# One block for the first expert layer and the recurrence, and another order in the opening of the attention: a four-stage layer on one Trainium2 core

## The chip, the cores and the metric

The kernel runs on 1 core of one Trainium2 chip. The metric is the device time of one execution in microseconds (us). Engines are named as in the profile: PE (TensorE), DVE (VectorE), ACT (ScalarE), POOL (GpSimd), SP (SyncE, which here only issues transfers). A profile is taken of one execution; its rows name lines of the kernel before as L12.

## What is computed

Eight sequences of 512 tokens with 128 features pass four residual stages, each on the layer-normalised tokens, all in float32:

```
x = x + attention(layernorm(x))      # linear attention with a quadratic feature map, and a 64-wide window
x = x + experts(layernorm(x))        # router: best of 8 experts, silu(x w1a) * (x w1g) @ w2, times its probability
x = x + recurrence(layernorm(x))     # k, v, r = (x*mix + previous*(1-mix)) W ; decaying sums of exp(k), exp(k) v
x = x + experts(layernorm(x))        # the same weights again
```

In the recurrence out = sigmoid(r) * (sum of exp(k) v) / (sum of exp(k) + 1e-8) @ Wo, where each channel's sums decay by exp(-exp(time_decay)) a token.

## The kernel before, in words

The program is a row of blocks: attention, route 1, experts 1, recurrence, route 2, experts 2. A block holds one instruction stream for each engine; engines wait for each other by semaphores, and a block ends when all engines have drained.

**Attention** (`build_attention`). One list of jobs, written by `plan()`, is walked by every engine in the same order; each engine does its part of a job and skips the rest, so an engine waits in order. A batch is one sequence. Its jobs: `turn` (transposes the normalised tokens `hn` into `hT`), three `proj` (query, feature key, key; each result is split in three bfloat16 parts: ACT copies the first, DVE makes the rest in L552 to L555), `v`, 16 `unit`s with two halves each (scores on PE, L620 or L634; weights on ACT, L487 or L491; causal mask on POOL, L429; three units later the sums on PE, L668), eight `max` (window scores on PE, L642 and L649; DVE reduces them, L591) and one `negmax` (the maxima, split by DVE and taken through memory into the query rows that units 12 to 15 need). Scores lie in six PSUM banks: half-units use banks 0 to 3, a `max` takes banks 4 and 5 together, and the side jobs (`turn`, `proj`, `v`, `negmax`) take 4 and 5 in turn. In steady batches the `proj` jobs of batch b+2, `v` of b+1 and, from unit 8 on, `max` of b+1 run inside batch b. Batch 0 has nothing ahead of it: `plan()` puts `turn` of batch 2 behind unit 1, its first two `proj` behind unit 3, its third and `v` of batch 1 behind unit 5, and the eight `max` of batch 0 between unit 2 and unit 7, `negmax` behind unit 8 (`late`, L132 to L160).

SP issues the attention's transfers in one order of its own: it stores the parts of a batch, waits for them, and loads them back as rows of `k2s` (feature keys), `qs` (queries) and `ks` (keys). For batches 0 and 1 (L340 to L363) each load waits for the one ahead: the first heads of `k2s` and `qs`, then `ks`, the rest of `qs`, the rest of `k2s`, the stores of batch 1, then `k2s`, `qs`, `ks` of batch 1, and behind them the loop over batches, which begins with `negmax(0)`. Before unit 0 PE runs 44 matmuls of the identity (L726), and `q_first` and `k2_first` are waited for behind them.

Constants have to be filled: `ks[0]`, `ks[1]` with ones (DVE, L529 and L564, before the statistics of batch 0 and behind `proj` of batch 1), `vpad[0]` (DVE, L559, with the last `proj` of batch 0) and `vpad[1]` (POOL, L408, behind `maskq`, L400 to L407).

**Route** (`build_route`) normalises all tokens, computes the expert of each and sorts them into 39 slots of 128 tokens of one expert. SP stores X for the gathers (L873), in route 1 loads the experts' weights (L878, L879: 6 MB), and when `pmax` is there stores `xn` (L882) and waits for all (L887).

**Experts** (`build_experts`). POOL gathers a slot's tokens by an indirect transfer (L1066) and scatters the results (L1077); ACT and DVE copy the slot's w1 halves (L1092, L1121), PE transposes the tokens (L1148) and multiplies (L1155, L1166). At the end POOL waits for the last eight scatters; then all engines drain and meet, POOL clears the semaphores, and they meet again.

**Recurrence** (`build_rwkv`). SP loads X back from memory, a batch at a time (L1246). ACT issues nine loads of weights (L1296 to L1300) and computes three small exponentials (L1302 to L1304), PE transposes the four weights (L1392), DVE makes mixed copies of them (L1440 to L1448) and then goes on to the statistics of batches 0 to 3 (L1418). POOL makes scales, ACT normalises, PE turns and multiplies, and so on for each batch.

## Time and profile before

| | us |
|---|---|
| three runs: median (lowest to highest) | 894.75 (890.19 to 895.49) |
| profiled execution, its time | 888.22 |
| profiled execution, span from first to last instruction | 886.50 |
| mean granted TensorE clock in it | 0.894 of full |

Busy shares of the span: PE 80%, DVE 55%, ACT 46%, POOL 45%. The span is the time from the first to the last instruction on the core; 1.72 us of the execution's time lie around it. A busy PE is not a PE at its peak, since matmuls are pipelined and their ends are modelled. In a row of the timeline, the bracket tells how long the engine had been idle before and what ended that; "SPq", "POOLq" and the like are an engine's own queue (issues, drains, branches).

### The profile page before, as it was taken

To read this page: it belongs to the slowest core of one execution; us is meant where nothing else is said; L and a number is where in the kernel's file an instruction comes from. 1 tells how busy PE (TensorE), PEld (TensorE's weight loads), DVE (VectorE), ACT (ScalarE), POOL (GpSimd) and SP (SyncE) were. 2 spreads that over 40 slices of the span, in tenths; PEclk is the share of its full clock that TensorE was granted. 3 is DMA by queue.
4 is the path that set the end of the run, shared out by engine and by line. 5 is a ranking of instruction groups with operands and counts; after the bars stand their busy time and mean duration, and the time that the engine had idled before them with its cause. 6 is when DMAs were issued, how large, how long until landed. Compare 5 with 4: busy or idle time off the path is not lost. (4 is left out here: it accounts for less than half of the span.)

```text
span 886.5 us, 23524 instructions
## 1 busy us (share of the span) xinstructions
PE 711.8 (80%) x9087; PEld 498.5 (56%) x9087; DVE 490.3 (55%) x1110; ACT 410.4 (46%) x593; POOL 402.4 (45%) x638
## 2 busy tenths in 40 slices
PE   5577899999998989995719999951998472999994
PEld 3223545454545455544719999940444371999994
DVE  7864556455555553506574555523599657455552
ACT  2254677767776767781113333312575111333331
POOL 2865252515252425242135666622596413566652
PEclk9797999999999999998558999985899655999997
DMA  6693444434343432003982222204000326222220
GB/s 181 142 208 119 92 137 86 137 73 144 81 142 81 142 75 41 8 3 60 276 151 66 64 66 68 64 19 107 1 0 1 59 37 112 60 65 63 66 62 2
DMA packets 67243, 74.50 MB, mean 84 GB/s; under 512 B 10811, under 2 KB 59581, under 8 KB 65024
## 3 DMA queue, kind: packets, MB, share of 16 engines
q1 hardware_dynamic: 59600, 57.80, 28.2%
q0 software_dynamic: 6240, 14.93, 6.2%
q8 instruction: 76, 1.25, 0.6%
q10 hardware_dynamic: 1296, 0.27, 0.2%
q14 instruction: 31, 0.25, 0.1%
HBM read 40.63 MB, written 32.80 MB: 83 GB/s over the span
## 5 line engine op out<-in xcount | busy, mean ns | idle before, releaser
L487 ACT ACTIVATE prob<-scores 128x768 f32<-128x768 f32 (+1 forms) x192 | 165.1, 882 | 73.6 <-PE scores L620 72.7
L429 POOL TENSOR_SCALAR_AFFINE_SELECT prob<-prob 128x256 f32<-128x256 f32 x256 | 100.5, 408 | 197.2 <-ACT prob L487 195.6
L1155 PE MATMUL ffn_up<-ffn_xTs,ffn_w1c 128*128 128x128 f32 x1248 | 156.5, 279 | 1.0 <-DVE ffn_xTs L1126 1.0
L1155 PEld LDWEIGHTS ffn_up<-ffn_xTs,ffn_w1c 128*128 128x128 f32 x1248 | 149.7, 196 | 1.5 <-issue 1.5
L668 PE MATMUL acc<-prob,vpad 128*32 128x64 f32 (+4 forms) x3072 | 131.2, 298 | 11.4 <-issue 11.4
L1101 ACT ACTIVATE ffn_sa<-ffn_up 128x512 f32<-128x512 f32 x78 | 46.6, 597 | 156.5 <-PE ffn_up L1155 156.5
L591 DVE TENSOR_REDUCE mx<-scores 128x8 f32<-128x1024 f32 x64 | 78.3, 1223 | 70.4 <-PE scores L649 70.4
L1166 PE MATMUL ffn_y_ps<-w2s,ffn_hgT 128*128 x624 | 90.0, 287 | 4.0 <-DVE ffn_hgT L1137 2.0
L1066 POOL DMA_INDIRECT ffn_xt<-ffn_xn_dram,tokens x78 | 76.2, 977 | 36.4 <-issue 23.2
L1166 PEld LDWEIGHTS ffn_y_ps<-w2s,ffn_hgT 128*128 128x128 f32 x624 | 75.6, 191 | 21.6 <-issue 21.5
L1137 DVE TENSOR_TENSOR ffn_hgT<-ffn_up,ffn_sa 128x512 f32<-128x512 f32 x78 | 53.9, 691 | 44.0 <-PE ffn_up L1155 44.0
L668 PEld LDWEIGHTS acc<-prob,vpad 128*32 128x32 f32 x3072 | 55.5, 110 | 40.1 <-issue 30.6
L491 ACT ACTIVATE prob<-scores 128x1024 f32<-128x1024 f32 x64 | 65.1, 1023 | 27.7 <-PE scores L634 26.0
L620 PE MATMUL scores<-qs,k2s 48*128 48x256 bf16 (+3 forms) x512 | 69.1, 310 | 5.0 <-ACT prob L487 3.7
L1111 DVE SCALAR_TENSOR_TENSOR ffn_yo<-ffn_y_ps,ffn_xt 128x128 f32<-128x128 f32 x78 | 27.4, 351 | 69.7 <-PE ffn_y_ps L1166 69.7
L620 PEld LDWEIGHTS scores<-qs,k2s 48*128 48x128 bf16 x512 | 20.4, 94 | 66.5 <-issue 59.9
L1077 POOL DMA_INDIRECT out_dram<-ffn_yo,tokens x39 | 39.4, 1011 | 40.1 <-issue 24.0
L1077 POOL DMA_INDIRECT x_dram<-ffn_yo,tokens x39 | 39.3, 1008 | 40.2 <-issue 23.4
L1092 ACT ACTIVATE ffn_w1c<-w1s 128x512 f32 x78 | 48.3, 622 | 19.0 <-PEq L825 18.7
L642 PE MATMUL scores<-maskq,identb 64*64 64x512 bf16 x256 | 27.3, 408 | 14.2 <-DVE mx L591 3.4
L522 DVE COPY sums_sb<-acc 128x512 f32<-128x512 f32 x32 | 22.1, 690 | 27.8 <-PE acc L668 26.7
L1121 DVE COPY ffn_w1c<-w1s 128x512 f32 x78 | 33.8, 433 | 3.8 <-PEq L825 3.1
(213 smaller groups left out, 1105.3 us busy)
## 6 DMA issues: line engine op xcount, KB each, us to landing
parts_dram<-parts SPq DMA_DIRECT2D x40, 256.0 KB, 2.9
ks<-parts_dram SPq DMA_DIRECT2D x16, 384.0 KB, 4.6
k2s<-parts_dram SPq DMA_DIRECT2D x14, 384.0 KB, 4.7
qs<-parts_dram SPq DMA_DIRECT2D x14, 384.0 KB, 4.6
parts_dram<-parts SPq DMA_DIRECT2D x40, 128.0 KB, 3.0
ffn_xn_dram<-xn SPq DMA_DIRECT2D x8, 516.0 KB, 11.7
ffn_xn_dram<-X SPq DMA_DIRECT2D x8, 512.0 KB, 11.1
w1s<-in_L_ffn_w_dram SPq DMA_DIRECT2D x8, 512.0 KB, 7.4
```

The lines of the kernel that those rows point to most:

```text
L429: sel = nc.gpsimd.affine_select(out=m, in_=m, compare_op=ALU.is_ge, fill=0.0, base=0, pattern=[[0, 2], [1, P]], channel_multiplier=-1)
L487: nc.scalar.activation(prob[:, n % RP, a, :].rearrange("p (h n) -> p h n", h=2)[:, :, 0:w], sc[:, slot:slot + 2, 0:w], ACT.Square, bias=1. ...
L491: nc.scalar.activation(prob[:, n % RP, a, :], wide(slot), ACT.Exp, scale=float(HD) ** -0.5)\
L591: V.tensor_reduce(mx[:, u, :, n, :], sc[:, slot:slot + 2, :].rearrange("p h (w k) -> p h w k", k=P), AX.X, ALU.max, negate=True).then_inc( ...
L620: mm = nc.tensor.matmul(sc[:, slot + hh, col:col + T - P * kc], k2s[u][rows, p, P * kc:P * kc + P], qs[u][rows, p, P * kc:], start=True, s ...
L668: mm = nc.tensor.matmul(acc[32 * g:32 * g + 32, j // 2, col:col + width], vpad[u][:, w, 4 * g + j, :], prob[:, n % RP, a, at[hh]:at[hh] + ...
L1066: nc.gpsimd.indirect_dma_start(out=xt[:, s % R, :], out_offset=None, in_=xn_dram, in_offset=bass.IndirectOffsetOnAxis(ap=tokens[:, s, 0:1] ...
L1077: nc.gpsimd.indirect_dma_start(out=rows_out, out_offset=bass.IndirectOffsetOnAxis(ap=tokens[:, s, 1:2], axis=0), in_=yo[:, s % R, :], in_o ...
L1092: nc.scalar.activation(w1c[:, s % 2, 0, :], w1s[:, bass.ds(e, 1)].rearrange("p e a n -> p (e a) n")[:, 0, :], ACT.Copy).then_inc(wa_s, 1)
L1137: nc.vector.tensor_tensor(hgT[:, s % Q].rearrange("p k n -> p (k n)"), up[:, s % 2, 1, :], sa[:, s % Q, :], ALU.mult).then_inc(hg_s, 1)
L1155: mm = nc.tensor.matmul(up[:, s % 2, a, P * k:P * k + P], w1c[:, s % 2, a, P * k:P * k + P], xT[:, s % R, :], start=True, stop=True)
L1166: mm = nc.tensor.matmul(y_ps[:, s % 2, 0:P], hgT[:, s % Q, k, :], w[:, k, :], start=k == 0, stop=k == KF - 1)
```

## The change

1. **Order in batch 0.** In `plan()` `turn` of batch 2 comes behind unit 0, its first two `proj` behind unit 1, its third and `v` of batch 1 behind unit 2; the eight `max` of batch 0 come two to a unit in units 3 to 6, one behind each half; `negmax` behind unit 7. SP loads `qs` and `ks` of batch 1 first, then does `negmax(0)`, then loads `k2s` of batch 1. DVE does the statistics of X's third group ahead of the tokens of batch 1, and the tokens of batch 2 with the fourth group's statistics directly behind `proj` of batch 0.
2. **Fills.** `ks[0]` and `ks[1]` are written by ACT at its very start (two instructions of 4160 elements a lane, from a column of ones that POOL writes). `vpad[0]` is written by POOL, ahead of `maskq`.
3. **Semaphores of the attention** are cleared by POOL inside route 1, between its scales and its wait for `tile_s`.
4. **One block.** The recurrence's code becomes the tail of each engine's stream in the block of experts 1, with no drain, meeting or clear between. SP itself waits for the last eight scatters and then loads X. Tiles of the experts (`sa`, `hgT`, `w1c`) and their PSUM banks are used again.
5. **Weights of the recurrence.** The nine loads are issued by SP in route 1, behind the experts' weights and ahead of its wait for `pmax_s`. The exponentials (ACT, ahead of its first w1 copy), the transposes (PE, ahead of slot 0) and the mixed copies (DVE, behind its first two w1 copies and ahead of the first token copy) run at the start of experts 1.

```diff
@@ plan
+            jobs.append(("unit", b, n, 0, 0))
+            if b == 0 and 3 <= n < 7:
+                jobs.append(("max", 0, 2 * n - 6, 0, 4))
+            jobs.append(("unit", b, n, 1, 2))
+            if b == 0 and 3 <= n < 7:
+                jobs.append(("max", 0, 2 * n - 5, 0, 4))
...
-            if n == late and ahead:
+            if n == 0 and ahead:
                 extra("turn", b + 2, 0)
...
-            if n == 2 + late and ahead:
+            if n == (2 if behind else 1) and ahead:
                 extra("proj", b + 2, 0)
                 extra("proj", b + 2, 1)
-            if n == 4 + late:
+            if n == (4 if behind else 2):
...
-            if b == 0 and 2 <= n < 8:
-                jobs += [("max", 0, m, 0, 4) for m in ((n - 2,) if n < 6 else (2 * n - 8, 2 * n - 7))]
-            if b == 0 and n == 8:
+            if n == 7 and not behind:
                 extra("negmax", 0, 0)
@@ build_attention, SP
-            load_k2(1)
             load_q(1)
             sp.wait_ge(pads_s, 2)
             load_k(1)
+            negmax(0)
+            load_k2(1)
             for b in range(B):
-                negmax(b)
+                if b:
+                    negmax(b)
@@ build_attention, POOL
+            nc.gpsimd.memset(one[:], 1.0).then_inc(one_s, 1)
...
             scales(2)
+            pad_values(0)
             ch.link(nc.gpsimd.memset(maskq[:], 0.0))
...
+            pad_values(1)
@@ build_attention, ACT
+            act.wait_ge(one_s, 1)
+            for u in range(2):
+                nc.scalar.activation(ks[u][:], one[:].broadcast_to([P, WIN + NP * T]), ACT.Copy).then_inc(pads_s, 1)
@@ build_attention, DVE
-            V.memset(ks[0][:], 1.0).then_inc(pads_s, 1)
...
                 if kind == "k2weight":
+                    statistics(2)
                     tokens_in(1)
...
                 if (kind, b, n) == ("proj", 0, 2):
-                    statistics(2)
-                    ch.link(V.memset(vpad[0][:], 0.0))
...
-                if (kind, b, n) == ("proj", 1, 2):
-                    V.memset(ks[1][:], 1.0).then_inc(pads_s, 1)
                     tokens_in(2)
                     statistics(3)
+                if (kind, b, n) == ("proj", 1, 2):
                     statistics(4)
@@ build_route
+                mixing.load(sp)
             sp.wait_ge(pmax_s, 1)
...
+            if spent:
+                nc.clear_and_free_semaphores(spent)
             pool.wait_ge(tile_s, 1)
@@ build_experts (with the recurrence in experts 1 only)
+        @block.sync
+        def _(sp):
+            if rwkv:
+                for s in range(SLOTS - R, SLOTS):
+                    sp.wait_ge(stored[s % R], uses(s))
+                rwkv.sync(sp)
...
             weights(0)
             weights(1)
+            if rwkv:
+                rwkv.prepare_vector(dve)
             dve.wait_ge(tr_s, 1)
...
+            if rwkv:
+                rwkv.prepare_tensor(pe)
             pe.reg_load(number[0], expert[0:1, 0:1])
```

## Rows read from the trace of the kernel before

**Rows 1.** Stages: start:end, us, busy of PE PEld DVE ACT POOL, clock, DMA share, GB/s.
```profile
30.13:98.80 68.67, 43.83 (x757) 20.62 (x756) 41.12 (x78) 31.85 (x38) 40.20 (x73) 0.83 0.61 143
98.80:141.69 42.89, 40.81 (x827) 22.70 (x828) 24.25 (x42) 31.87 (x40) 16.22 (x40) 1.00 0.43 112
...
591.10:613.56 22.46, 1.11 (x4) 0.71 (x4) 3.12 (x14) 1.78 (x4) 0.10 (x1) 0.50 0.43 108
```

**Rows 2.** Timeline of PE, 30 to 145 us: start, us, work, [idle before, what ended it].
```profile
41.00 1.11 PE L707 MATMUL scores<-ident,hn 128*128 128x128 f32 x4 [8.01 <-DVE hn L515]
...
76.01 0.64 PE L642 MATMUL scores<-maskq,identb 64*64 64x512 bf16 x4 [2.23 <-DVE nm L574]
...
98.34 0.35 PE L649 MATMUL scores<-ks,qs 48*64 48x128 bf16 x10 [1.80 <-issue]
...
124.33 0.41 PE L642 MATMUL scores<-maskq,identb 64*64 64x512 bf16 x4
```

**Rows 3.** Timeline of DVE, 14 to 90 us.
```profile
15.23 0.43 DVE L554 CAST parts<-rem 128x512 bf16<-128x512 f32 x1
...
23.22 3.47 DVE L559 MEMSET vpad<- 128x4096 f32 x1 [0.80 <-issue]
...
28.16 1.46 DVE L555 TENSOR_TENSOR parts<-rem,parts 128x512 bf16<-128x512 f32 x1
...
32.33 2.32 DVE L554 CAST parts<-rem 128x512 bf16<-128x512 f32 x1
...
64.22 1.22 DVE L591 TENSOR_REDUCE mx<-scores 128x8 f32<-128x1024 f32 x1 [0.83 <-PE scores L649]
```

**Rows 4.** Timeline of POOL, 22 to 45 us.
```profile
27.94 1.14 POOL L403 TENSOR_SCALAR_AFFINE_SELECT maskq<-maskq 64x1024 bf16<-64x1024 bf16 x1
...
30.72 3.65 POOL L408 MEMSET vpad<- 128x4096 f32 x1
```

**Rows 5.** Timeline of ACT, 0 to 60 us.
```profile
11.00 0.60 ACT L463 ACTIVATE hT<-scores 128x512 f32<-128x512 f32 x1 [2.22 <-PE scores L707]
...
44.99 1.02 ACT L487 ACTIVATE prob<-scores 128x1024 f32<-128x1024 f32 x1 [0.84 <-PE scores L620]
```

**Rows 6.** Timeline of SP's issues, 14 to 100 us.
```profile
21.36 0.80 SPq L292 DMA_DIRECT2D k2s<-parts_dram  x2
...
52.85 0.80 SPq L299 DMA_DIRECT2D k2s<-parts_dram  x2
```

**Rows 7.** One microsecond of the DMA (columns as in rows 1).
```profile
67.00:68.00 1.00, 0.35 (x3) 0.14 (x4) 0.50 (x1) 0.00 (x0) 0.92 (x2) 1.00 0.35 49
```

**Rows 8.** Timeline of all engines, 585 to 614 us: from the last scatter to the recurrence.
```profile
590.12 0.98 POOL L1077 DMA_INDIRECT x_dram<-ffn_yo,tokens  x1 [2.09 <-DMA x_dram<-ffn_yo,tokens]
599.92 6.43 SPq L1246 DMA_DIRECT2D X<-x_dram  x8
...
609.89 0.17 DVE L1440 TENSOR_SCALAR rwkv_old<-rwkv_mix 128x3 f32<-128x3 f32 x1 [9.21 <-DMA rwkv_tf<-L_attn_b_time_first_dram]
...
613.56 0.68 DVE L1418 BATCH_NORM_STATS2 stats<-X 128x6 f32<-128x128 f32 x3
```

**Rows 9.** What stands at the end of an experts block (L1032): ns min/median/max, first, last.
```profile
L1032 POOLq DRAIN  x6: 34/104/6437, 592.6 to 886.2; - x6
```

**Rows 10.** Transfers issued from 586 to 600 us: KB each, median us to landing.
```profile
X<-x_dram SPq DMA_DIRECT2D x1, 256.0 KB, 3.2
...
x_dram<-ffn_yo,tokens POOLq DMA_INDIRECT x2, 2.3
```

**Rows 11.** The profile's page, DMA queues: ACT's (packets, MB, share of 16 engines).
```profile
q10 hardware_dynamic: 1296, 0.27, 0.2%
```

**Rows 12.** Timeline of SP's issues, 440 to 462 us (route 1).
```profile
443.21 8.53 SPq L882 DMA_DIRECT2D ffn_xn_dram<-xn  x4
```

**Rows 13.** Timeline of DVE, 440 to 470 us (start of experts 1).
```profile
461.83 0.92 DVE L1121 COPY ffn_w1c<-w1s 128x512 f32 x2 [1.95 <-PEq L825]
465.50 0.29 DVE L1126 COPY ffn_xTs<-ffn_xT_ps 128x128 f32<-128x128 f32 x1 [2.75 <-PE ffn_xT_ps L1148]
```

More of the change, by code:

```diff
@@ L133, in plan @@
         for n in range(UNITS):
-            jobs += [("unit", b, n, 0, 0), ("unit", b, n, 1, 2)]
-            late = 0 if behind else 1
+            jobs.append(("unit", b, n, 0, 0))
[4 more added lines that the diff above has]
+                jobs.append(("max", 0, 2 * n - 5, 0, 4))
             if n == 0 and behind:
                 extra("negmax", b, 0)
-            if n == late and ahead:
+            if n == 0 and ahead:
                 extra("turn", b + 2, 0)
@@ L221, in build_attention @@
         same = sb("same", [P, H])
+        one = sb("one", [P, 1])
         feat = sb("feat", [P, P])
@@ L396, in _, with pad_values @@
             nc.gpsimd.memset(hT[:, :, 0:WIN], 0.0).then_inc(const_s, 1)
+            def pad_values(u):
+                ch.link(nc.gpsimd.memset(vpad[u][:], 0.0))
+                for s in range(2):
+                    nc.gpsimd.memset(vpad[u][:].rearrange("p w (h s) r -> p (w h) s r", s=2)
+                                     [:, :, s, SUM * s + HD:SUM * s + HD + 1], 1.0).then_inc(vpad_s[u], 1)
             scales(0)
@@ L407, in _ @@
             nc.gpsimd.memset(maskq[:, 0, 0:WIN], NEG).then_inc(maskq_s, 1)
-            ch.link(nc.gpsimd.memset(vpad[1][:], 0.0))
-            for s in range(2):
-                nc.gpsimd.memset(vpad[1][:].rearrange("p w (h s) r -> p (w h) s r", s=2)
-                                 [:, :, s, SUM * s + HD:SUM * s + HD + 1], 1.0).then_inc(vpad_s[1], 1)
+            pad_values(1)
             for kind, b, n, a, slot in jobs:
@@ L821, in build_route @@
 def build_route(nc, name, X, xn, ident, mv, rstd, stats, half, router_w, router_b, tokens, expert,
-                pmax, xn_dram, weights):
+                pmax, xn_dram, weights=None, mixing=None, spent=None):
     HALVES = NT // 2
@@ L1022, in _, with build_experts @@
             V.scalar_tensor_tensor(tokens[:, :, 1], found[:, 0, :], float(P), low[:], ALU.mult, ALU.add)
-def build_experts(nc, name, ident, w1s, w2s, expert, tokens, xn_dram, rows_out):
+def build_experts(nc, name, ident, w1s, w2s, expert, tokens, xn_dram, rows_out, recurrence=None):
     R = 8
@@ L1056, in build_experts @@
             "pool_goes"))
+        rwkv = Recurrence(nc, ctx, sem, banks, sa, hgT, w1c, *recurrence) if recurrence else None
         block = ctx.enter_context(nc.Block())
@@ L1190, in _, with __init__ @@
             second_layer(SLOTS - 1)
-def build_rwkv(nc, X, x2_dram, xn, ident, mv, rstd, stats, half, time_decay, time_first, mix_k, mix_v, mix_r,
-               Wk_b, Wv_b, Wr_b, Wo_b):
-    LEAD = 3
-    with ExitStack() as ctx:
+            if rwkv:
+                rwkv.tensor(pe)
+LEAD = 3
+PREPARED = 3
+class Recurrence:
+    def __init__(self, nc, ctx, stage_sem, banks, sa, hgT, w1c, X, x2_dram, xn, ident, mv, rstd, stats, half, mixing):
         def sb(n, shape, dt=F32):
             return ctx.enter_context(nc.sbuf_tensor(f"rwkv_{n}", shape, dt))
-        sems = []
@@ L1359, in _, with prepare_tensor, tensor @@
             result(B - 1)
-        @block.tensor
-        def _(pe):
+        def prepare_tensor(pe):
+            pe.wait_ge(w_in, 16 * 9)
+            for k in range(4):
+                tr = nc.tensor.transpose(wT_ps[:, P * k:P * k + P], wraw[:, k, :], ident[:])
+            tr.then_inc(tr_s, 1)
+        def tensor(pe):
             def turn(b):
@@ L1388, in out @@
                 mm.then_inc(out_s, 1)
-            pe.wait_ge(w_in, 16 * 9)
-            for k in range(4):
-                tr = nc.tensor.transpose(ps[:, 0, 0, P * k:P * k + P], wraw[:, k, :], ident[:])
-            tr.then_inc(tr_s, 1)
             turn(0)
@@ L1408, in _, with prepare_vector, vector @@
             out(B - 1)
-        @block.vector
-        def _(dve):
+        def prepare_vector(dve):
             V = nc.vector
             ch = Chain(dve, vch)
+            V.memset(xT[:, :, 0], 0.0)
+            V.memset(sk[:, :, 0], 0.0)
+            V.memset(sv[:, :, 0], 0.0)
+            V.memset(lamw[:], 1.0)
+            dve.wait_ge(w_in, 16 * 9)
+            ch.link(V.tensor_scalar(old[:], mix[:], -1.0, 1.0, ALU.mult, ALU.add))
+            dve.wait_ge(tr_s, 1)
+            ch.link(V.tensor_copy(wT[:].rearrange("p k n -> p (k n)"), wT_ps))
+            for k in range(3):
+                V.tensor_scalar(wcur[:, k, :], wT[:, k, :], mix[:, k:k + 1], None, ALU.mult)
+                w = V.tensor_scalar(wold[:, k, :], wT[:, k, :], old[:, k:k + 1], None, ALU.mult)
+            w.then_inc(w_s, 1)
+            dve.wait_ge(lam_s, 2)
+            ch.link(V.tensor_scalar(lamw[:], lamw[:], lam[:], None, ALU.mult))
+        def vector(dve):
+            V = nc.vector
+            ch = Chain(dve, vch)
+            ch.at(PREPARED)
             def statistics(b):
```

123 lines of the change are left out of this document (61 added, 62 removed).

## Prediction, written before the changed kernel was run

> **What bounds the kernel now.** I first cut the span into stages. The profiled execution has two stretches that cost far more than their work. Batch 0 of the attention takes 68.7 us, batch 1 takes 42.9 us, with PE busy for 40.8 of them; batch 0 has no more scores to compute, yet PE is busy for only 43.8 of its 68.7 [rows 1]. And from 591.10 to 613.56, between the last scatter of experts 1 and the recurrence's first statistics, no engine is busy for more than 3.1 of 22.5 us [rows 1]. So 25.8 us and some 22 us are what the two large edits can reach at most. The steady batches, the slots of the experts and the body of the recurrence keep their instructions and stay as they are.
>
> Next I read PE's timeline of batch 0 for its gaps. The largest is 8.0 us ahead of `turn` of batch 2 at 41.00, ended by DVE's `hn` [rows 2]. The DVE timeline tells why: the fill of `vpad[0]` takes 3.47 us [rows 3], that of `ks[1]` stands behind it, and a cast of 0.43 us at 15.23 takes 2.32 us at 32.33 [rows 3]. The first `max` of batch 1 runs at 76.01, again behind DVE [rows 2]. Then SP's issues: they are one chain, from the first loads at 21.36 to `k2s`, `qs` and `ks` of batch 1 from 52.85 on [rows 6]; the DMA engines work on these until about 67.3, since the microsecond from 67 has a share of 0.35 at 49 GB/s [rows 7]. In the kernel before nobody waits for them. For the second stretch the timeline of all engines from 585 us shows the order: last scatter, a long silence, loads, statistics [rows 8].
>
> **The change part by part.** All sums are against the profiled execution, 888.22 us.
>
> *Ahead of unit 0.* DVE loses the fill of `ks[0]`, which ended at 5.25. What follows needs X, the weights and POOL, and PE then works without a gap to its 44 identity matmuls, so I take 0.3 us (between 0 and 1.2). ACT's two fills: 1024 elements take 1.02 us [rows 5], so 4160 take at most 4.1 us and the two are over by 10.3 us, having begun at 2.07 behind a table load. The first copy that PE's chain needs is `hT` at 11.00, with ACT idle for 2.22 us ahead of it [rows 5]: that idle time hides them. If the copy ran at half that rate, the cover would be gone and 8 us would be lost.
>
> *DVE and POOL in the opening.* `vpad[0]` moves to POOL, ahead of `maskq`: 3.65 us, by the row of `vpad[1]` [rows 4]. Its statistics now come some 9 us earlier, so POOL fills from about 14 to 18 us, and `maskq` follows to 24. DVE makes the parts of `proj` of batch 0 from 14.4 to 20.2. The row of the cast at 32.33 shows what that means: it lasts 2.32 us and ends at 34.65, 0.28 us behind POOL's fill, which ran from 30.72 to 34.37 [rows 3, 4]. So a cast that meets the fill waits for its end. The first cast, at about 15, waits to 17.8; the second meets the mask's work and is done by 20.4. The parts that SP waits for come 3.0 us later than before. Less the 0.3 us gained, the chain of SP's loads moves by +2.7 us (between -0.3, if they miss each other, and +6, if every cast waits for one POOL instruction). Unit 0 itself is covered: its heads land near 26.5 to 29.2, and the identity matmuls run to 29.8.
>
> The Trainium skill, SBUF — State Buffer, section SBUF: two separate sides, says that an operation of VectorE with two SBUF inputs, too, shuts out and is shut out by a GpSimd operation that reads SBUF. The subtraction at 28.16 took 1.46 us beside the mask's select at 27.94 and bears it out [rows 3, 4]. By that rule one more of the subtractions ahead of the loads would wait some 0.8 us, and the sum would be 868.0 in place of 867.2.
>
> *Order of batch 0.* Behind `proj` of batch 0 DVE now makes `hn` of batch 2 (1.1 us), one group's statistics (2.3) and the nine steps of batch 1's parts (2.0 us each `proj`, and a wait for the fill of `vpad[1]`). `turn` of batch 2 needs bank 4, which the first step of batch 1's last `proj` frees, at about 31.6. So the 8.0 us gap goes; late next is that step: `turn` at 31.7, 9.3 us earlier. `hT` follows at 33.0, units 1 and 2 and the four side jobs by 40, and the first `max` of batch 0 at 40.3 (before: 43.3). A `max` then follows the other every 2.05 us, the 1.22 us of DVE and the 0.83 us in which it waits for the next scores [rows 3]; eight take 16.4 us, to 56.7. `negmax` frees its bank 2.6 us later, at 59.3.
>
> But the first `max` of batch 1 also needs `qs` and `ks` of batch 1. SP's chain is not shortened: loads at 52.85 + 2.7 = 55.5. Three loads took until 67.3, 4.7 us each; now two stand first, so `ks` lands at about 55.5 + 0.7 + 2 x 4.7 = 65.6. That transfer is the wait which takes the place of the one removed: `max` at 65.6 and not 59.3. Everything behind it in PE's queue waits, and so ACT. Before, it ran at 76.0, so 10.4 us are gained here.
>
> From there to the end of batch 0 a steady batch takes 141.69 - 124.33 = 17.4 us [rows 1, 2]. Before it took 98.80 - 76.01 = 22.8, 5.4 more: a low clock at its start (an identity product 0.64 us, 0.41 at full clock) and stalls of PE that no engine ended, one of them 1.80 us [rows 2]. PE again idles for some 6 us ahead of it, so I keep 3.8 of the 5.4 (between 0 and 5.4). Batch 1 then starts at 65.6 + 21.2 = 86.8: **-12.0 us**. `negmax(0)` on SP stands ahead of `k2s` of batch 1 now: its split at 58.7 waits in the DMA queue behind the two loads, its four small loads follow at 67, `k2s` at 68 and lands at 74, ahead of 86.8. The bounds: with transfers early and no stall -19; with the chain 6 us late and all 5.4 kept, -7. The steady batches are PE's and keep their length.
>
> *Route 1.* Clearing the attention's semaphores is one more instruction of POOL in 23 us in which it waits; nothing. Nine loads go into SP's queue ahead of the stores of `xn` and into a busy DMA. ACT's queue held these nine, 0.2% of 886.5 us, 1.8 us [rows 11]. SP's stores of `xn` start at 443.21 and take 8.53 us to issue [rows 12]; DVE had been done for 1.95 us when experts 1 began, since SP waited for their landing [rows 13]. So the nine cost their DMA time, **+1.8 us** (between 0 and the issue of nine, 4.9 us by ACT's row of it from 599.92).
>
> *Start of experts 1.* PE's four transposes, ACT's three exponentials and DVE's twelve short instructions run while the first gather flies. DVE ends its copies at 462.75; fills, copy and mixes take 3.3 us, to 466.1, and the first token copy was at 465.50 [rows 13]: **+0.6 us** (0 to 2).
>
> *The join.* The last scatter is issued at 590.12 and lands 2.3 us later, at 592.4 [rows 8, 10]. POOL's drain then lasts 6.4 us [rows 9], the meeting and clear 0.9, and SP loads X at 599.92. DVE waits 9.2 us for the weights and then needs to 613.56 for its mixes [rows 8]. After the change SP waits for the scatters itself and issues at 592.5; the first 256 KB take 3.2 us [rows 10], so statistics start at 595.7 in place of 613.56: **-17.9 us**. Later batches' X lands about a microsecond apart, faster than DVE's 1.2 us for each. The table load for the exponential moves behind the last expert slot, where ACT waits for scales. What ran in POOL's drain isn't shown; if its instructions are held as long, the first scale comes at 599.0 and not 597.0, 2.1 us later.
>
> Sum: -12.0 + 1.8 + 0.6 - 17.9 = **-27.5 us**, 888.22 - 27.5 = 860.7 for a profiled execution. The runs' median lies 6.5 us above that execution; against it I predict **867.2 us**, its own range 860 to 874.
>
> **The rivals.**
> - *The transfers don't bind.* DVE and POOL miss each other, the loads of batch 1 land by 60 and PE keeps its clock: 60 + 17.4 + 2 = 79.4, a gain of 19.4 in the attention, 859.8 us. For it: the POOL fill can come behind the first cast. Against: the share of 1 to 67 us.
> - *The opening gives little.* Each cast meets a POOL instruction, the chain comes 6 us late, the first `max` of batch 1 at 69.0 and the tail costs 22.8: batch 1 at 91.8, a gain of 7, 872.2 us. For it: the 2.32 us. Against: most casts of the trace take 0.43.
> - *The join and the loads cost more.* POOL held for 2.1 us, nine issues for 4.9 in place of 1.8: 872.4 us. Nothing shows either in mid-kernel, where POOL issues every 1.25 us.
> - *It doesn't do what it says.* Weights arrive late, and the first slot waits for them as the statistics did, 9.2 us: 876.4. Against: they are issued ahead of `xn`, for which everything waits.
> - *Slower: the clock.* The granted clock was 0.83 in batch 0 and 1.00 in batch 1 [rows 1]. If PE's wait ahead of 65.6 is followed by the lower level (1.2 GHz) for whole batches, each costs 40.8 x (0.64/0.41 - 1) = 23 us [rows 1, 2]. From 1.2 such batches on the gain is gone; two give 913. For it: the low clock behind the gaps before. Against: it came back within batch 0, behind an 8 us gap.
>
> **How the numbers follow.** About 1% (8.9 us) can be told from no change. Forecast 0.50, transfers 0.18, little 0.16, costlier join 0.08, weights late 0.04, clock 0.04. The range 856 to 878 holds the first four and half of the fifth. Faster by over 1% (under 885.8) 0.94, within 0.03, slower 0.03.
>
> **What would show it.** Right: `turn` of batch 2 near 32; the first `max` of batch 1 ended by a transfer near 65; batch 1 at 87; statistics of the recurrence 5 us behind the last scatter's issue; a first token copy in experts 1 less than 1 us later. Wrong: a first `max` of batch 1 ended by DVE near 60, casts of 0.43 us throughout, an ACT fill that `hT` waits for, or POOL's first scale 3 us behind the statistics.

## The result and the profile after

| | before | after |
|---|---|---|
| median, same chip | 894.34 us (890.19 to 895.49) | 867.44 us (866.77 to 874.17) |
| the same again, another chip | 886.60 us (880.82 to 891.01) | 864.49 us (861.44 to 868.38) |
| profiled execution (span) | 888.22 us (886.5) | 866.77 us (864.8) |

The ratio is 0.9726 [0.9685, 0.9768], and 0.9767 [0.9725, 0.9808] on the other chip. The forecast of 867.2 us stands 0.2 us from the median. That is closer than its steps were: between the two profiled executions the time fell by 21.45 us, where the sum of the steps had said 27.5, and the 6.5 us between the profiled execution of before and its median did not repeat after (0.7 us). So the steps are judged by the stages.

The stages of the changed kernel, in the columns of [rows 1]: batch 0 of the attention, and from the last scatter's end to the recurrence's statistics.
```profile
30.71:94.33 63.62, 44.07 (x755) 20.93 (x756) 34.63 (x60) 31.63 (x38) 30.56 (x64) 0.87 0.67 158
586.29:590.51 4.22, 0.00 (x0) 0.00 (x0) 0.00 (x0) 0.00 (x0) 0.10 (x2) 0.50 0.43 130
```
Batch 0 went from 68.67 to 63.62 us with the same work of PE; the join from 22.46 to 4.22. PE's timeline shows what batch 0 waits for now.
```profile
33.38 0.61 PE L647 MATMUL scores<-qs,k2s 48*128 48x512 bf16 x2 [2.28 <-DVEq L586]
35.13 1.09 PE L734 MATMUL scores<-ident,hn 128*128 128x128 f32 x4 [1.14 <-DVEq L586]
...
44.94 0.41 PE L669 MATMUL scores<-maskq,identb 64*64 64x512 bf16 x4
...
68.06 0.64 PE L669 MATMUL scores<-maskq,identb 64*64 64x512 bf16 x4 [4.91 <-DMA ks<-parts_dram]
...
82.74 0.35 PE L661 MATMUL scores<-qs,ks 51*128 51x64 bf16 x12 [2.37 <-issue]
...
93.87 0.32 PE L676 MATMUL scores<-ks,qs 48*64 48x128 bf16 x9 [2.32 <-issue]
94.33 0.61 PE L647 MATMUL scores<-qs,k2s 48*128 48x512 bf16 x2
```
The 8.01 us ahead of `turn` [rows 2] are gone: it runs at 35.13. The first `max` of batch 1 starts at 68.06; PE's wait ahead of it is ended by the transfer of `ks`, as forecast, but 2.5 us later. Then two waits of PE that no engine ends, 2.37 and 2.32 us, and batch 1 starts at 94.33 (before: 98.80).

SP's issues in that stretch, and then the landings of what was issued from 54 to 69 us (KB each, median us to landing):
```profile
24.39 0.80 SPq L315 DMA_DIRECT2D k2s<-parts_dram  x2
...
42.96 0.78 SPq L315 DMA_DIRECT2D k2s<-parts_dram  x2
46.94 6.29 SPq L303 DMA_DIRECT2D parts_dram<-parts  x11
55.35 0.80 SPq L322 DMA_DIRECT2D qs<-parts_dram  x2
56.19 2.31 SPq L322 DMA_DIRECT2D ks<-parts_dram  x2
```
```profile
qs<-parts_dram SPq DMA_DIRECT2D x2, 384.0 KB, 7.4
ks<-parts_dram SPq DMA_DIRECT2D x2, 384.0 KB, 10.6
```
The first load moved from 21.36 [rows 6] to 24.39 and the load of batch 1's `qs` stands at 55.35: 0.3 us later and 0.2 us earlier than the prediction's chain. `ks` took 10.6 us to land (the median of its two transfers).

The join, all engines of the changed kernel (against [rows 8]):
```profile
585.31 0.98 POOL L1109 DMA_INDIRECT x_dram<-ffn_yo,tokens  x1 [2.09 <-DMA x_dram<-ffn_yo,tokens]
587.66 5.46 SPq L1293 DMA_DIRECT2D X<-x_dram  x8
...
590.51 0.87 DVE L1478 BATCH_NORM_STATS2 stats<-X 128x6 f32<-128x128 f32 x4 [6.06 <-DMA X<-x_dram]
...
591.89 0.23 POOL L1303 TENSOR_SCALAR rstd<-mv 128x4 f32<-128x4 f32 x1 [4.08 <-DVE mv L1481]
...
603.56 1.28 ACT L1374 ACT_TABLE_LOAD   x1 [2.08 <-DVE rwkv_kmin L1486]
```
X is loaded 2.35 us behind the last scatter's issue (9.80 before), the statistics follow 2.85 us later (13.64 before), and POOL's scale comes right behind them. The last row was not forecast: the load of the table for the exponential waits for the clamp and takes 1.28 us of ACT's time there.

### The profile page after: what moved, and what is told of

The parts are those of the page before. It is cut to its first block and busy times, and to the rows that moved or that the text cites. A ratio compares the mean times of both kernels' runs of the same rounds, so it can differ in the third digit from the quotient of the medians.

```text
span 864.8 us, 23504 instructions
## 1 busy us (share of the span) xinstructions
PE 712.8 (82%) x9087; PEld 501.0 (58%) x9087; DVE 484.6 (56%) x1105; ACT 417.1 (48%) x595; POOL 402.8 (47%) x642
## 5 line engine op out<-in xcount | busy, mean ns | idle before, releaser
L1204 PE MATMUL ffn_banks<-ffn_xTs,ffn_w1c 128*128 128x128 f32 x1248 | 157.8, 281 | 1.3 <-DVE ffn_xTs L1173 1.3
L1204 PEld LDWEIGHTS ffn_banks<-ffn_xTs,ffn_w1c 128*128 128x128 f32 x1248 | 150.8, 198 | 1.8 <-issue 1.8
L1144 ACT ACTIVATE ffn_sa<-ffn_banks 128x512 f32<-128x512 f32 x78 | 46.6, 597 | 158.2 <-PE ffn_banks L1204 158.2
L1215 PE MATMUL ffn_banks<-w2s,ffn_hgT 128*128 x624 | 90.0, 287 | 3.9 <-DVE ffn_hgT L1184 2.0
L1215 PEld LDWEIGHTS ffn_banks<-w2s,ffn_hgT 128*128 128x128 f32 x624 | 75.8, 192 | 21.4 <-issue 21.4
L1184 DVE TENSOR_TENSOR ffn_hgT<-ffn_banks,ffn_sa 128x512 f32<-128x512 f32 x78 | 54.0, 692 | 44.0 <-PE ffn_banks L1204 44.0
L1156 DVE SCALAR_TENSOR_TENSOR ffn_yo<-ffn_banks,ffn_xt 128x128 f32<-128x128 f32 x78 | 27.4, 351 | 69.4 <-PE ffn_banks L1215 69.4
L1109 POOL DMA_INDIRECT out_dram<-ffn_yo,tokens x39 | 39.6, 1016 | 40.3 <-issue 24.6
L555 DVE COPY sums_sb<-acc 128x512 f32<-128x512 f32 x32 | 22.1, 690 | 28.4 <-PE acc L695 27.2
## 6 DMA issues: line engine op xcount, KB each, us to landing
ffn_xn_dram<-xn SPq DMA_DIRECT2D x8, 516.0 KB, 10.1
ffn_xn_dram<-X SPq DMA_DIRECT2D x8, 512.0 KB, 10.8
```

The lines of the kernel that those rows point to most:

```text
L1109: nc.gpsimd.indirect_dma_start(out=rows_out, out_offset=bass.IndirectOffsetOnAxis(ap=tokens[:, s, 1:2], axis=0), in_=yo[:, s % R, :], in_o ...
L1184: nc.vector.tensor_tensor(hgT[:, s % Q].rearrange("p k n -> p (k n)"), up[:, s % 2, 1, :], sa[:, s % Q, :], ALU.mult).then_inc(hg_s, 1)
L1204: mm = nc.tensor.matmul(up[:, s % 2, a, P * k:P * k + P], w1c[:, s % 2, a, P * k:P * k + P], xT[:, s % R, :], start=True, stop=True)
L1215: mm = nc.tensor.matmul(y_ps[:, s % 2, 0:P], hgT[:, s % Q, k, :], w[:, k, :], start=k == 0, stop=k == KF - 1)
```

## The experiments

Stage lengths, from the timelines of one profiled execution each, in us. Opening: start of batch 1's first `max` and of batch 1. Route 1: SP's first issue to DVE's first copy of the experts. X: last scatter's issue to X's load. Statistics: from there.

| | first `max` (1) | batch 1 | route 1 | X | statistics | profiled us |
|---|---|---|---|---|---|---|
| before | 76.01 | 98.80 | 49.76 | 9.80 | 13.64 | 888.22 |
| after | 68.06 | 94.33 | 51.48 | 2.35 | 2.85 | 866.77 |
| after, again | 68.77 | 93.97 | 48.84 | 2.35 | 2.78 | 862.86 |
| join alone | 77.50 | 99.94 | 48.80 | 2.34 | 2.70 | 870.04 |
| opening alone | 68.51 | 92.06 | 48.83 | 9.80 | 13.40 | 875.94 |
| weights late | 68.61 | 91.37 | 48.82 | 2.35 | 2.82 | 862.75 |
| drain back | 68.93 | 94.70 | 48.83 | 8.90 | 2.75 | 869.61 |
| SP unpaced | 66.92 | 89.77 | 48.83 | 2.34 | 2.69 | 861.15 |
| fills on ACT | 67.42 | 90.55 | 48.83 | 2.36 | 2.83 | 859.56 |
| remainders first | 69.09 | 92.37 | 48.84 | 2.35 | 2.87 | 862.61 |
| three opening edits | 59.78 | 83.22 | 48.84 | 2.36 | 2.74 | 852.40 |
| two of them | 64.80 | 88.11 | 48.84 | 2.35 | 2.71 | 858.67 |
| three and early Exp | 64.81 | 87.98 | 48.84 | 2.34 | 2.94 | 858.19 |
| the same, loads held | 64.08 | 87.02 | 48.82 | 2.35 | 2.74 | 853.54 |

**Which part gives what.** Two kernels. The join alone is the changed kernel with the whole of `plan` and `build_attention` taken from before, fills, order and SP's stream:
```diff
-            if n == 0 and ahead:
+            if n == late and ahead:
                 extra("turn", b + 2, 0)
...
-            load_q(1)
-            sp.wait_ge(pads_s, 2)
-            load_k(1)
-            negmax(0)
             load_k2(1)
+            load_q(1)
+            sp.wait_ge(pads_s, 2)
+            load_k(1)
```
The opening alone is the kernel before with these two functions taken from after, so the same diff the other way round. Item 3 of the change, the clearing of the attention's semaphores in route 1, is in neither.


> The changed kernel with the opening and attention of the kernel before. Mine, by the stages of the two traces (route 1 +1.7, experts 1 +1.0, join -18.2, recurrence +0.7, rest +0.7): 14.1 us below the profiled 888.2, so 874 in the profile, and 878 to 881 as a median beside 894 (ratio 0.982 to 0.986); route 1 starts at 412.1 as before. Rival, that the parts help each other (the opening only pays with the merged block, or the other way round): a sum of the two parts' gains that misses the whole change's by over 4 us.

> The kernel before with only the opening and attention of the changed kernel. Mine: what the trace of the whole change shows up to route 1, -7.6 us: 880.7 in the profile, 885 to 888 as a median beside 894 (ratio 0.990 to 0.993), first max of batch 1 at 68, batch 1 at 94, route 1 at 404.5. By the prediction's own term (-12) it would be 876 in the profile and 882 as a median. Rival, that something outside the opening (the early allocation of the recurrence's buffers) delays it in the changed kernel: first max of batch 1 near 65.6.

Measured beside a before of 889.99: join alone 871.39, ratio 0.981 [0.976, 0.986]; opening alone 878.56, ratio 0.989 [0.985, 0.994]. The gains, 18.6 and 11.4 us, add to 30.0, where the whole change gave 26.9 and 22.1 on two chips. The intervals are about 4 us wide to each side, so this shows neither that the parts help each other nor that they don't; the stages are the same as in the whole change, each in its place. The join is the larger part. Both kernels came out faster than expected, in the profile 870.0 and 875.9 us for 874 and 880.7. The rival of the second falls: with the opening alone the first `max` of batch 1 starts at 68.51, so nothing outside the opening delays it.

**The join: barrier or weights?** The early weights were undone inside the one block, and in another kernel the barrier's drain was put back alone.
Late weights: the loads leave `build_route`, and ACT, DVE and PE each prepare behind the last slot.
```diff
-                mixing.load(sp)
...
-            if rwkv:
-                rwkv.prepare_scalar(act)
...
             if rwkv:
+                recurrence[-1].load(act)
+                rwkv.prepare_scalar(act)
                 rwkv.scalar(act)
```
The drain put back:
```diff
             if rwkv:
+                pool.drain().then_inc(drained, 1)
                 rwkv.gpsimd(pool)
...
+                sp.wait_ge(drained, 1)
                 rwkv.sync(sp)
```


> The changed kernel, still one block, but with the nine loads issued by ACT behind its last slot and the weights prepared behind the last slot. Mine: the X load still follows the last scatter by 2.4 us; the loads are issued from ACT's last Silu on (580.4 to 585.3) and land 5 us behind the last issue, the preparation takes 3.7, so the statistics wait 3 to 4 us longer than in the changed kernel, and route 1 gives 1.7 back: 868 to 869. Rival, that the early weights alone carry the 10.8 us that lay between X's load and the statistics: about 876.

> The changed kernel with one drain of POOL put between the last scatters and the load of X, nothing else of the barrier. Mine: the drain is what the barrier's 6.4 us were, X's load follows the last scatter by 7 to 10 us in place of 2.4: 872 to 874.5. Rival, that the scatters have landed by then and the drain costs nothing, the price before having been the branches and semaphores of the barrier: within 1 us of 866.8.

The drain, timeline of the kernel with it:
```profile
583.47 0.98 POOL L1110 DMA_INDIRECT x_dram<-ffn_yo,tokens  x1 [2.08 <-DMA x_dram<-ffn_yo,tokens]
592.37 5.36 SPq L1296 DMA_DIRECT2D X<-x_dram  x8
...
595.12 0.87 DVE L1481 BATCH_NORM_STATS2 stats<-X 128x6 f32<-128x128 f32 x4 [12.51 <-DMA X<-x_dram]
```
X comes 8.90 us behind the scatter in place of 2.35: 6.55 us for one drain, the 6.4 of [rows 9]. The expected 7 to 10 us are met, and the rival, that a drain behind landed scatters is free, falls. The time of 869.6 us lies under the expected 872 to 874.5, which was counted from the first profile of the changed kernel with its longer route 1.

The late weights, timelines of ACT and DVE of that kernel:
```profile
576.30 0.38 ACTq L124 DMA_DIRECT2D rwkv_wraw<-in_L_attn_b_Wk_dram  x1
...
580.15 0.47 ACTq L128 DMA_DIRECT2D rwkv_tf<-L_attn_b_time_first_dram  x1
580.65 1.28 ACT L1338 ACT_TABLE_LOAD   x1 [3.76 <-issue]
```
```profile
582.37 0.46 DVE L1457 TENSOR_SCALAR rwkv_old<-rwkv_mix 128x3 f32<-128x3 f32 x1 [0.80 <-DMA rwkv_tf<-L_attn_b_time_first_dram]
...
587.02 0.88 DVE L1475 BATCH_NORM_STATS2 stats<-X 128x6 f32<-128x128 f32 x4 [1.02 <-DMA X<-x_dram]
```
Both expectations were wrong: nothing is lost. ACT is free behind its last Silu at 576.3 and issues the nine loads while PE and DVE finish the last slot and the scatter flies; DVE has prepared all by 586.0 and still waits 1.02 us for X. In this form the last Exp table load falls into the gap too. So within one block the early weights are worth nothing that this execution shows: taking the barrier away had already let the loads start. The 10.8 us between X's load and the statistics are bought by either edit (the run with the drain has the early weights and also keeps 2.75), so they belong to neither alone. The whole barrier with the early weights was not run.

**The opening.** Three edits of the changed kernel, one by one and at once: SP's three waits for landings taken out; POOL's fills of `vpad` given to ACT; DVE's `hn` and statistics of batch 2 put behind the remainders of batch 1.
```diff
             load_k(0)
-            sp.wait_ge(k_loaded[0], LOADED)
             load_heads(0, 2, qs[0], q_loaded[0])
-            sp.wait_ge(q_loaded[0], LOADED)
             load_heads(1, 2, k2s[0], k2_loaded[0])
-            sp.wait_ge(k2_loaded[0], LOADED)
             store_all(1)
```
The fills, POOL's two calls removed and four of ACT in place of its two (the first pair at its start, the second behind `v` of batch 0):
```diff
-            pad_values(0)
...
-            pad_values(1)
...
-            for u in range(2):
-                nc.scalar.activation(ks[u][:], one[:].broadcast_to([P, WIN + NP * T]), ACT.Copy).then_inc(pads_s, 1)
+            pad_keys(0)
+            pad_values(0)
...
+                    if b == 0:
+                        pad_keys(1)
+                        pad_values(1)
```
The remainders first:
```diff
-                if (kind, b, n) == ("proj", 0, 2):
+                if (kind, b, n) == ("proj", 1, 2):
                     tokens_in(2)
                     statistics(3)
```


> The changed kernel with three of SP's waits gone: it no longer waits for the landings of ks, of the rest of qs and of the rest of k2s of batch 0 before it issues the next transfer. Mine: the last link of the opening is SP's chain, and its pacing is what makes the stores of batch 1 start at 46.9 although the parts are ready at about 45.7 for the last and at 41.5 for the first; the stores start at 41 to 43, qs and ks of batch 1 are issued 3 to 4 us earlier, the first max of batch 1 starts at 63 to 65 in place of 68.1 to 68.9, and batch 1 some 3 us earlier. Rival, that the DMA engines are the limit there (their share is 0.7 in that stretch): ks(0) and the rests land later by as much as SP issues earlier, the first max of batch 0 slips by 2 us or more, and the first max of batch 1 stays at 67 to 69.

> The changed kernel with all fills of vpad taken from POOL and made by ACT (vpad of batch 0 in place of ks of batch 1, which it fills with the other vpad behind batch 0's values). Mine: DVE's cast of 2.55 us at 15.15 and its hn of 3.84 us at 24.48 stand beside POOL's fills only; without these the cast takes under 1.2 and the hn 1.1 us, the parts of batch 0 are ready 1.5 to 2.5 us earlier, unit 0 starts at 28 to 29.5 in place of 30.7 to 31.4 and its second half at 29.5 to 31 in place of 33.4; the first max of batch 0 comes 2 us earlier. Rival, that POOL's selects for the mask, which then meet the casts from 14 us on, hold DVE as the fills did: unit 0 within 0.5 us of before.

> The changed kernel with DVE's hn and statistics for batch 2 moved behind the remainders of batch 1. Mine: the second half of unit 0 waits only for banks 2 and 3, which the remainders free; the second half starts within 1 us of the first (at 31 to 32 in place of 33.4 to 33.5), the turn of batch 2 then waits for hn and starts at 35 to 37; the first max of batch 1 hardly moves (67 to 69), since SP's chain ends last. Rival, that the 2 us carry through the opening: first max of batch 1 at 66 to 66.5, batch 1 two us earlier.

> The three edits above at once. Mine: they add up where each has its own place: unit 0 at 28 to 29.5 with its second half within 1 us, the first max of batch 0 at 41 to 43, the first max of batch 1 at 60 to 62, batch 1 at 85 to 88 (91 to 95 in the changed kernel). This is what the prediction had taken the opening to be (65.6 and 86.8). Rival, that DVE's maxes (8 at 2.05 us from the first on) and the unit work of batch 0 set the end whatever the transfers do: batch 1 not before 90.

DVE's timeline of the changed kernel, with POOL filling `vpad` from 13.91 to 17.42 and again from 24.16 to 27.68:
```profile
15.15 2.55 DVE L587 CAST parts<-rem 128x512 bf16<-128x512 f32 x1
17.74 0.69 DVE L588 TENSOR_TENSOR parts<-rem,parts 128x512 bf16<-128x512 f32 x1
...
20.38 1.46 DVE L588 TENSOR_TENSOR parts<-rem,parts 128x512 bf16<-128x512 f32 x1
...
24.48 3.84 DVE L548 TENSOR_SCALAR hn<-X,mv,hs 128x128 f32<-128x128 f32 x4
```
POOL's timeline beside it:
```profile
13.91 3.51 POOL L424 MEMSET vpad<- 128x4096 f32 x1
...
20.20 1.09 POOL L438 TENSOR_SCALAR_AFFINE_SELECT maskq<-maskq 64x1024 bf16<-64x1024 bf16 x1
...
24.16 3.52 POOL L424 MEMSET vpad<- 128x4096 f32 x1
```
DVE's timeline with the fills on ACT:
```profile
15.26 1.23 DVE L592 CAST parts<-rem 128x512 bf16<-128x512 f32 x1
16.53 1.46 DVE L593 TENSOR_TENSOR parts<-rem,parts 128x512 bf16<-128x512 f32 x1
...
22.63 1.33 DVE L553 TENSOR_SCALAR hn<-X,mv,hs 128x128 f32<-128x128 f32 x4
```
The cast falls from 2.55 to 1.23 us and `hn` from 3.84 to 1.33, near what was expected; the cast then meets the mask's work, so the chain gains 1.1 us only (the first load at 23.27). Unit 0 starts at 29.95, between the two expectations, and the first `max` of batch 0 at 39.96, 5 us earlier, more than either said. Yet batch 1's first `max` hardly moves: PE waits 8.19 us for `ks`, because SP, which waits for three landings on the way, issues the stores at 45.70 (46.94 in the changed kernel) and the load of `qs` at 55.76 (55.35).

Without SP's waits the stores start at 35.50, well ahead of the expected 41 to 43, and the load of `qs` at 48.75, 6.6 us earlier than in the first profile of the changed kernel. The rival, that the DMA engines are full, falls: batch 0's first `max` stays at 44.99. But batch 1's comes only at 66.92, for the expected 63 to 65, and PE waits for no transfer ahead of it: the eight `max` of batch 0, one every 2.05 us from 44.99 on, now end last, at 63.3, and PE's own work follows. Part of this is no chain of DVE's: with three matmuls of the last `max` to go PE stands still for 1.57 us with no engine to wait for, and the 5.2 us of work behind that ran at a granted clock of 0.50, the lower level. In the changed kernel the same work took 3.1 us at full clock. With the remainders first, the first `max` of batch 1 doesn't move at all, as expected (69.09).

In the five executions with the changed opening and none of these edits, batch 1 starts at 93.3 us in the mean. All three edits at once give 83.22, 10.1 us earlier than that mean and better than expected, in a single execution. Alone they gave 3.5, 2.7 and 0.9. Each is a single execution, and the five lie 3.3 us apart: 89.77 and 90.55 are below all of them, 92.37 is among them. The reading that fits is that two chains of about equal length stood behind each other, SP's and DVE's; either edit alone lays the other bare.

**A version that beats both.** The three edits, and a small Exp ahead of the recurrence's tokens so that its table is loaded while ACT waits. Beside it the changed kernel itself, and two of the three edits, SP unpaced and the fills on ACT.
```diff
         def scalar(act):
+            nc.scalar.activation(etd[:], td[:], ACT.Exp)
```


> The three edits of the opening together, and one small Exp of ACT ahead of the recurrence's tokens, so that ACT loads its table while the last scatters land. Mine: the opening gives 11 us as in the run of the three edits (batch 1 at 83 in place of 91 to 95) and the table's 1.28 us no longer stand between the first clamp and the first exponential: 12 to 16 us below the changed kernel on the same chip, 35 to 39 below the kernel before (ratio 0.956 to 0.961). Rival, that later stages give the gain back (the clock, the DMA of routing): under 8 us below the changed kernel.

> The changed kernel, unedited, beside the others on the same chip. Mine: ratio 0.968 to 0.977 to the kernel before; the stretch from the start of route 1 to the first slot of experts 1 takes 48.8 us as in every other run of the changed kernel's block (51.5 in its first profile, which was DMA's chance). Rival, that the nine loads cost routing their 1.7 us: 50.5 to 51.5 again.

> Two of the three edits of the opening: the fills on ACT and SP without its three waits, but DVE's hn and statistics of batch 2 ahead of the remainders again. Mine: with the fills gone, hn takes 1.1 to 1.3 us and the remainders are no longer late, so the pair gives all of it: first max of batch 1 at 59 to 61, batch 1 at 82 to 85. Rival, that the order of DVE's work still counts: first max of batch 1 at 62 to 64.

It measured 857.42, ratio 0.970 [0.965, 0.974], 7.1 us below the changed kernel on the same chip: by its number, under 8 us, the rival. (Its six executions, 855.4 to 864.3, overlap with the changed kernel's, 861.4 to 868.4.) But the rival's mechanism, that later stages give the gain back, is a small part of it: batch 1 itself starts at 87.98 and not at 83, 6.0 us earlier than in the changed kernel beside it, and the later stages together take 1.6 of these back, none more than 0.7, which is within the differences between single executions. The changed kernel itself takes 48.84 us in route 1, as expected, so the rival of that run falls.

ACT loads the table at 572.27 and the first Exp of the keys starts 13.1 us behind the statistics in place of 14.3 in the first profile; but soon behind it ACT waits 1.18 us for PE. What is missing is in the opening again, PE's timeline and one microsecond of the DMA:
```profile
54.31 0.38 PE L677 MATMUL scores<-ks,qs 48*64 48x128 bf16 x13
59.60 0.32 PE L677 MATMUL scores<-ks,qs 48*64 48x128 bf16 x3 [4.90 <-issue]
```
```profile
q1 hardware_dynamic: 28, 0.18, 100.1%
q8 instruction: 1, 0.02, 8.8%
```
PE stands still for 4.90 us with three matmuls of batch 0's last `max` to go, and waits for no engine; behind that it runs at a granted clock of 0.50 for the 5.2 us up to batch 1's first `max`. From 56 to 57 us, among the loads of `qs` and `ks` (48 to 58), one packet of 0.02 MB comes on the queue for instructions. The kernel with two edits shows the same, 4.92 us at the same three matmuls, so the order of DVE's work is not what it lacks: up to there it keeps pace (first `max` of batch 0 at 39.54). Both values expected for its first `max` of batch 1, 59 to 61 and 62 to 64, were missed (64.80). In the one execution of the three edits that packet came at 47 to 48 us, ahead of the loads, and no wait followed.

The last run holds the loads back.
```diff
             sp.wait_ge(k_stored[1], SPLIT_K)
+            sp.wait_ge(maxed, 5)
             load_q(1)
```


> The kernel of the last timed run (three edits of the opening, Exp early) with one wait added: SP issues the loads of qs and ks of batch 1 only behind batch 0's fifth max. In that run PE stood still for 4.9 us with three matmuls of batch 0's last max to go, and one packet of the instruction queue came at 56 to 57, in the middle of those loads (48 to 58). Mine: PE waits there for its own instructions, whose fetch is late behind the loads; held back to about 51, the loads let it pass, the stall goes (under 0.5 us), ks lands at 62 to 63.5 and the first max of batch 1 starts there in place of 64.8: 1 to 2.5 us better. Rival, that the stall has nothing to do with the loads or that the fetch is asked for only at 54: the stall stays at 2 us or more and the first max of batch 1 comes at 64.5 or later.

PE's timeline, and the DMA from 52 to 54 us:
```profile
56.41 0.41 PE L671 MATMUL scores<-maskq,identb 64*64 64x512 bf16 x4 [1.10 <-DVE mx L620]
56.62 0.42 PE L678 MATMUL scores<-ks,qs 48*64 48x128 bf16 x16
...
64.08 0.41 PE L671 MATMUL scores<-maskq,identb 64*64 64x512 bf16 x4 [4.01 <-DMA ks<-parts_dram]
```
```profile
q1 hardware_dynamic: 20, 0.16, 42.0%
q8 instruction: 1, 0.02, 4.8%
```
The sixteen matmuls run through; the packet came at 53.2, ahead of most of the loads. But that the loads alone hold it back is not shown. In this run the DMA moved nothing from 49 to 53 us,
```profile
DMA packets 0, 0.00 MB, mean 0 GB/s; under 512 B 0, under 2 KB 0, under 8 KB 0
```
and the packet still did not come before 53.2, where it had come at 47.3 in the one execution of the three edits. The start of batch 1's `max` gained 0.7 us only, less than expected, since `ks` itself now lands at 64. The kernel measured 854.53, ratio 0.964 [0.958, 0.970], 32 us below the kernel before and the lowest ratio here. Its interval overlaps with that of the kernel without this wait, so that the wait itself helps is not shown.

## Why the prediction was right, and where its steps were not

**The join (-17.9): right, 18.2 measured**, in both halves: X 2.35 us behind the scatter's issue for 2.4, the statistics 5.2 for 5.6. The price of the drain was right too (6.55 for 6.4). What the prediction had not seen is that its second half, the waiting weights, was not the early weights' own: the merge alone buys it.

**The opening (-12.0): right in what ends last, too large in size.** In the five executions with this opening and no edit to it, batch 1 starts at 93.3 us in the mean (91.37 to 94.70), in the two with the old one at 99.4: -6.1 us. Two terms were mis-sized.
- *"`ks` lands at about 55.5 + 0.7 + 2 x 4.7 = 65.6."* The issue of `qs` at 55.5 was met in the first profile (55.35); in the four others it came at 56.70 to 57.23, behind stores that landed later. And from this issue to the last landing of `ks` it took 11.0 to 12.4 us, not 10.1. The 4.7 us were a mean over three loads of before whose end was read from one microsecond's share [rows 7]. The rows to take are the landings themselves (before, KB each, median us from issue to landing):
```profile
qs<-parts_dram SPq DMA_DIRECT2D x2, 384.0 KB, 9.6
ks<-parts_dram SPq DMA_DIRECT2D x2, 384.0 KB, 13.3
```
Issued at 53.70 and 54.63, the second load was whole at 64.7 and the third at 69.2, not at 67.3. Two loads therefore took 11.9 us from the issue at 52.85, which would have put `ks` at 67.4. In four executions PE's wait ends with `ks`, at 68.06 to 68.93; in the fifth (weights late) `ks` was there at 67.70, and PE reached its `max` at 68.61 by its own work.
- *"I keep 3.8 of the 5.4."* The stretch from there to batch 1 takes 24.7 us in the mean, not 21.2 (nor the 22.8 of before). PE waits there once or twice for nothing that another engine does (2.37 and 2.32 us in the rows above), and its granted clock over the stretch was 0.82 to 0.86 in four of the five. In the fifth it was 1.00, and the stretch took 22.76 us with waits of 2.92 and 2.03; without these that is 17.8, near the 17.4 of a steady batch. So the prediction named both causes and kept too little for them.

Off the path, `turn` came at 35.1 and not 31.7, and the first `max` of batch 0 at 44.9 and not 40.3. The prediction let the second half of unit 0 run; it writes into two banks that DVE's remainders of batch 1 free, and these stand behind the 3.84 us of `hn`. That `hn` meets the second fill of `vpad` was not in the sum. That cost nothing here, as SP's chain ends later.

**DVE and POOL (+2.7): right.** Ahead of unit 0 DVE gained 0.1 us and not 0.3 (its first remainder starts at 14.32, before at 14.39); ACT's two fills are over at 9.31, ahead of `hT`, as taken. The first load moved by 3.0 us, and the row shows why: the cast that meets the fill ends with it (17.70 and 17.42). The Trainium skill's rule (SBUF — State Buffer, section SBUF: two separate sides), that an operation of VectorE with two SBUF inputs is shut out by a GpSimd operation that reads SBUF, and not by one that only writes, agrees with these rows: the subtraction took 1.46 us beside the mask's selects and 0.69 at 17.74 beside a fill. Moving the selects under other subtractions, as the run with the fills on ACT does, moved the 1.46 us to those. One subtraction ahead of the loads, at 20.38, took the 1.46 us that the estimate by this rule had given; the first load moved by 3.0 us, between the 2.7 of the sum and the 3.5 with that estimate.

**Route 1 (+1.8): 1.72 in the first profile, and still wrong.** The changed kernel's DVE ends its work at 452.34 and starts the experts at 455.99 with 3.65 us of idle time. In the run of the join alone, with the same nine loads in the same place, the rows are
```profile
460.64 0.20 DVE L1043 SCALAR_TENSOR_TENSOR tokens<-ffn_found,ffn_low 128x39 uint32<-128x39 f32 x1
461.85 0.92 DVE L1156 COPY ffn_w1c<-w1s 128x512 f32 x2 [1.01 <-PEq L843]
```
and route 1 takes 48.8 us in all twelve other executions, with the loads or without. That is DVE's own time and 1.0 us; the stores of `xn` land within it or, in the profiled executions of before (1.95 us idle) and after (3.65), not. The nine loads do move these stores back: SP starts them 31.9 to 33.0 us behind its first issue in ten executions, 31.1 in the three without the loads. But DVE ends later than they land, so the loads cost nothing that these runs can tell. In the first profile the stores started 35.2 us behind, as the issues ahead of them took longer, and only so the wait could be seen.

**Start of experts 1 (+0.6): 0.4 at its place, not told apart behind it.** The first token copy comes 4.0 to 4.1 us behind the first w1 copy, 3.7 before. From the first copy to the last scatter the runs with the early weights take 128.4 to 129.3 us, the three without 128.3 to 128.8.

**The table load (0): in another place than was taken.** It was taken to move behind the last slot. With the weights early, the Exp of the preparation runs at the start of experts 1, Silu takes the table again, and the next Exp is the first key; there the load takes its 1.28 us. That the kernel is longer by it is not shown. In the three executions in which the load came earlier, the time from the statistics to the end is 273.9 to 274.0 us, in the nine others of the one block 272.4 to 274.2.

**Not in the sum.** From batch 1's start to route 1 the first profile took 310.2 us where before took 313.3; the other executions lie at 308 to 313.5, and why is left open.

**What made up for it.** The 6.5 us between the profiled execution of before and its median were added whole. They were that execution's, not the kernel's, and stood in for the 6 us by which the opening fell short. That the forecast came within 0.2 us of the median is luck.

## What to carry to other kernels

Where two edits remove the same wait (a barrier ahead of loads, and loads moved ahead of the barrier), the second is worth nothing beside the first, and a sum of parts that reads each from the trace of before counts it once only by luck: build the one without the other. Where two chains are of about equal length, no single edit shows what both are worth; test them together. And a time that one profile seems to confirm to a tenth (1.72 for 1.8) is confirmed only when the kernel without the edit differs.

## What the runs showed of the hardware that was not expected

- PE can stand still for microseconds with no engine to wait for, at fixed places in its program. At one window product (`qs` with `ks`) with 12 matmuls to go it stood for 1.68 to 3.19 us in every run with the changed opening. At batch 0's last `max` with three to go it stood for 1.57, 4.90 and 4.92 us in the runs where the instruction queue's packet fell into the loads of `qs` and `ks`, and not at all where the packet came ahead of most of them or batch 0's `max` ran later. The kernel before has such waits too, 2.38, 0.99, 1.80 and 0.81 us at 70.44, 89.19, 98.34 and 102.98. The stretches between these places, in the run of three edits and the early Exp (columns as in [rows 1]):
```profile
59.60:78.10 18.50, 15.38 (x246) 6.30 (x245) 9.29 (x11) 10.45 (x12) 14.07 (x30) 0.84 0.59 158
78.10:87.52 9.42, 8.80 (x251) 5.59 (x252) 4.07 (x7) 6.14 (x6) 0.00 (x0) 0.82 0.38 97
87.52:92.16 4.64, 3.70 (x125) 2.55 (x124) 3.06 (x6) 3.24 (x4) 0.92 (x3) 1.00 0.45 95
```
PE begins 491, 503 and 249 matmuls and weight loads in them, and 490, 505 and 249 between the four waits of before: two, two and one times some 250. Each run has 76 packets of 0.02 MB on the instruction queue for 18,174 matmuls and weight loads, one for 239, and each of these waits ends 1.2 to 1.8 us behind the end of such a packet. So PE waits there for its own next instructions. What makes a packet late is not shown: with the loads held back it came at 53.2, though the DMA had moved nothing for four us. The Trainium skill (Runtime: NRT & Kernel Launch, section Instruction fetch mechanics) says that each engine fetches its instructions itself in blocks of 16 KiB and that crossing a block is mostly hidden. The size agrees with the packet of 0.02 MB; here the crossing cost up to 4.9 us.
- A drain of POOL takes 6.55 us although SP, by its own wait, would have loaded X 2.35 us behind the scatter's issue: the last scatter had landed 2.3 us behind its issue, long before the drain was over.
